# Projection stage of a decoder layer: the order of queries and output projection

### What does this kernel compute?

```python
QKV = jnp.einsum('bsd,ed->bse', X, W_in) + b_in
Q, K, V = jnp.split(QKV, 3, axis=-1)
Q = rope(Q, rot_dim)          # rot_dim = D // 2
K = rope(K, rot_dim)
A = jnp.sum(feature_map(K) * V, axis=-2)
Y = A[:, None, :] * Q
Y = jnp.einsum('bsd,ed->bse', Y, W_out) + b_out
return Y + X
# the layer: x = _layernorm(x + that)
```

### Which lines change?

TensorE does the queries of blocks 0 and 1 first, and then, for n from 2 on, the queries of n, a transpose, and the projection of n-1; the last projection stands behind the loop. The other engines follow: ScalarE's eviction of the queries and its high part of y become two functions, likewise VectorE's rotation and low part. The x of block 1 is loaded after the second weight piece and not behind the last, and the loads of the angles and of the residual rows move.

```diff
--- before.py
+++ after.py
@@ -497,28 +497,34 @@
                     for j in range(2):
                         sp.dma_start(xt_raw[:, j, :, :], x_t[bass.ds((n * 2 + j) * P, P), :]
                                      .rearrange("p (c s) -> p c s", c=C)).then_inc(x_loaded, 16)
+
+                def load_angles(n):
                     sp.wait_ge(roped, n)
                     sp.dma_start(cs[:, :, :, :], rope_cols[bass.ds(n * P, P), :]
                                  .rearrange("p (f j s) -> p f j s", f=2, j=2)).then_inc(cs_loaded, 16)
 
-                def load_rows(n):
-                    for j in range(2):
-                        t = n * 2 + j
-                        sp.wait_ge(o_read, t * 2 + 2)
-                        sp.dma_start(xr[:, :], x[bass.ds(t * P, P), :]).then_inc(xr_loaded, 16)
+                def load_rows(t):
+                    sp.wait_ge(o_read, t * 2 + 2)
+                    sp.dma_start(xr[:, :], x[bass.ds(t * P, P), :]).then_inc(xr_loaded, 16)
 
                 load_block(0)
+                load_angles(0)
                 for n in range(PIECES):
                     if n >= 2:
                         sp.wait_ge(w_lo_ready, n - 1)
                     i = n % C
                     src = w_in_t[i * P:(i + 1) * P, 0:D] if n < C else w_out_t[i * P:(i + 1) * P, :]
                     sp.dma_start(w_raw[:, n % 2, :], src).then_inc(w_loaded[n % 2], 16)
-
-                with sp.Fori(0, BLOCKS - 1) as n:
+                    if n == 1:
+                        load_block(1)
+                load_angles(1)
+                with sp.Fori(1, BLOCKS - 1) as n:
                     load_block(n + 1)
-                    load_rows(n)
-                load_rows(BLOCKS - 1)
+                    load_rows(n * 2 - 2)
+                    load_angles(n + 1)
+                    load_rows(n * 2 - 1)
+                for t in range(TILES - 4, TILES):
+                    load_rows(t)
 
             @block.scalar
             def _(act):
@@ -543,12 +549,14 @@
 
                 def queries(n):
                     act.wait_ge(y_lo_ready, n * C)
-                    act.wait_ge(o_ready, n * 4)
-                    act.wait_ge(a_ready, n + 1)
                     for i in range(C):
                         if i % 2 == 0:
                             act.wait_ge(q_ready, n * (C // 2) + i // 2 + 1)
                         act.activation(q_t[:, i, :], ps_q[:, i, :], ACT.Identity, bias=bq[:, i:i + 1]).then_inc(q_read, 1)
+
+                def scaled(n):
+                    act.wait_ge(o_ready, n * 4)
+                    act.wait_ge(a_ready, n + 1)
                     act.wait_ge(roped, n + 1)
                     act.wait_ge(q_read, n * C + C)
                     for i in range(C):
@@ -559,21 +567,31 @@
                     act.wait_ge(w_loaded[n % 2], 16 * (n // 2 + 1))
                     act.activation(w_hi[:, n // C, n % C, :], w_raw[:, n % 2, :], ACT.Copy).then_inc(w_hi_ready, 1)
                 act.wait_ge(bias_loaded, 32)
+                queries(0)
+                split(1)
                 act.wait_ge(w_lo_ready, PIECES)
                 for stored in (cols_hi_stored, cols_lo_stored):
                     act.sem_inc(stored, 16)
-                queries(0)
-                split(1)
+                scaled(0)
+                queries(1)
+                split(2)
                 columns(0)
-                with act.Fori(1, BLOCKS - 1) as n:
-                    store_columns(n * 2 - 2)
+                with act.Fori(2, BLOCKS - 1) as n:
+                    scaled(n - 1)
+                    store_columns(n * 2 - 4)
                     queries(n)
+                    columns(n * 2 - 3)
                     split(n + 1)
-                    columns(n * 2 - 1)
-                    store_columns(n * 2 - 1)
-                    columns(n * 2)
+                    store_columns(n * 2 - 3)
+                    columns(n * 2 - 2)
+                scaled(BLOCKS - 2)
+                store_columns(TILES - 6)
+                queries(BLOCKS - 1)
+                columns(TILES - 5)
+                store_columns(TILES - 5)
+                columns(TILES - 4)
+                scaled(BLOCKS - 1)
                 store_columns(TILES - 4)
-                queries(BLOCKS - 1)
                 for t in range(TILES - 3, TILES):
                     columns(t)
                     store_columns(t)
@@ -609,15 +627,16 @@
                 pool.wait_ge(half_ready, 1)
                 pool.wait_ge(bias_loaded, 32)
                 split(0)
-                with pool.Fori(0, BLOCKS - 1) as n:
-                    residual(n * 2)
+                split(1)
+                with pool.Fori(1, BLOCKS - 1) as n:
+                    residual(n * 2 - 2)
                     split(n + 1)
-                    root(n * 2)
-                    residual(n * 2 + 1)
-                    store(n * 2)
-                    root(n * 2 + 1)
-                    store(n * 2 + 1)
-                for t in range(TILES - 2, TILES):
+                    root(n * 2 - 2)
+                    residual(n * 2 - 1)
+                    store(n * 2 - 2)
+                    root(n * 2 - 1)
+                    store(n * 2 - 1)
+                for t in range(TILES - 4, TILES):
                     residual(t)
                     root(t)
                     store(t)
@@ -658,23 +677,28 @@
 
                 pe.sem_inc(o_read, 2)
                 queries(0, True)
+                queries(1)
                 pe.wait_ge(w_lo_ready, PIECES)
                 project(0, 0)
                 project(0, 1)
                 transpose(0)
-                with pe.Fori(1, BLOCKS) as n:
+                with pe.Fori(2, BLOCKS) as n:
                     queries(n)
-                    transpose(n * 2 - 1)
-                    project(n, 0)
-                    project(n, 1)
-                    transpose(n * 2)
+                    transpose(n * 2 - 3)
+                    project(n - 1, 0)
+                    project(n - 1, 1)
+                    transpose(n * 2 - 2)
+                transpose(TILES - 3)
+                project(BLOCKS - 1, 0)
+                project(BLOCKS - 1, 1)
+                transpose(TILES - 2)
                 transpose(TILES - 1)
 
             @block.vector
             def _(dve):
                 LINKS = 5
 
-                def rotate_and_split(b, n):
+                def rotate(b, n):
                     dve.wait_ge(y_lo_ready, n * C)
                     dve.tensor_copy(a_cur[:, :], a_all[:, bass.ds(b * C, C)]).then_inc(a_ready, 1)
                     dve.wait_ge(cs_loaded, n * 16 + 16)
@@ -689,6 +713,8 @@
                     dve.wait_ge(rot_chain, n * LINKS + 4)
                     dve.tensor_tensor(even, even, rot[:, 1, :, :], ALU.subtract).then_inc(rot_chain, 1)
                     dve.tensor_tensor(odd, odd, rot[:, 0, :, :], ALU.add).then_inc(roped, 1)
+
+                def scaled_lo(n):
                     for i in range(C):
                         dve.wait_ge(y_hi_ready, n * C + i + 1)
                         dve.scalar_tensor_tensor(out=y_lo[:, i, :], in0=q_t[:, i, :], scalar=a_cur[:, i:i + 1],
@@ -717,16 +743,24 @@
                     dve.wait_ge(w_hi_ready, n + 1)
                     dve.tensor_tensor(w_lo[:, n // C, n % C, :], w_raw[:, n % 2, :], w_hi[:, n // C, n % C, :],
                                       ALU.subtract).then_inc(w_lo_ready, 1)
-                rotate_and_split(0, 0)
+                rotate(0, 0)
+                scaled_lo(0)
+                rotate(0, 1)
                 residual_norm(0)
                 residual_norm(1)
                 columns_lo(0)
-                with dve.Fori(1, BLOCKS) as n:
-                    rotate_and_split(n // BPB, n)
-                    columns_lo(n * 2 - 1)
-                    residual_norm(n * 2)
-                    residual_norm(n * 2 + 1)
-                    columns_lo(n * 2)
+                with dve.Fori(2, BLOCKS) as n:
+                    scaled_lo(n - 1)
+                    rotate(n // BPB, n)
+                    columns_lo(n * 2 - 3)
+                    residual_norm(n * 2 - 2)
+                    residual_norm(n * 2 - 1)
+                    columns_lo(n * 2 - 2)
+                scaled_lo(BLOCKS - 1)
+                columns_lo(TILES - 3)
+                residual_norm(TILES - 2)
+                residual_norm(TILES - 1)
+                columns_lo(TILES - 2)
                 columns_lo(TILES - 1)
```

### Where does the old version spend its time?

How to read it: one execution, slowest core, us unless ns; L and a number is a source line. 1 busy time by engine, 2 the same in 40 slices (tenths; PEclk the granted TensorE clock), 3 DMA queues, 4 the chain that set the end, 5 groups by cost and what they waited for, 6 DMA issues and landing times. The chain is left out here.

```text
span 3337.8 us, 56498 instructions
## 1 busy us (share of the span) xinstructions
PE 3165.9 (95%) x19456; PEld 2625.0 (79%) x19456; DVE 1969.9 (59%) x3292; ACT 1103.4 (33%) x1697; POOL 1373.8 (41%) x685
## 2 busy tenths in 40 slices
PE   6999999995999999999699999999997999999997
PEld 4888888874888888888477777777775888888886
DVE  4555555453333333333566666666664888888887
ACT  3322222223212212212377777777772000000000
POOL 2654555441223223222366666666663222222221
PEclk9999999996999999999799999999998999999998
DMA  6655545544333333332666666666677111111110
GB/s 213 217 214 214 213 180 208 202 168 157 121 126 113 107 126 113 107 126 89 150 162 161 161 158 159 157 157 158 158 185 288 57 69 63 69 63 69 63 69 38
DMA packets 261890, 469.52 MB, mean 141 GB/s; under 512 B 84048, under 2 KB 150224, under 8 KB 261584
## 3 DMA queue, kind: packets, MB, share of 16 engines
q1 hardware_dynamic: 185632, 400.17, 39.4%
q10 hardware_dynamic: 71600, 51.91, 4.7%
q0 software_dynamic: 4608, 16.78, 1.3%
HBM read 308.75 MB, written 159.78 MB: 140 GB/s over the span
## 5 line engine op out<-in xcount | busy, mean ns | idle before, releaser
L949 POOL TENSOR_TENSOR at_w_lo<-at_w_full,at_w_hi 128x1152 f16<-128x1152 f32 x256 | 609.9, 2382 | 321.6 <-ACT at_w_hi L934 319.7
L1073 DVE TENSOR_REDUCE at_mx<-at_ps_m 128x1 f32<-128x512 f32 (+3 forms) x768 | 419.9, 554 | 243.0 <-PE at_ps_m L983 138.7
L930 ACT ACTIVATE at_w_full<-at_ps_s 128x512 f32<-128x512 f32 (+3 forms) x768 | 372.1, 485 | 279.7 <-PE at_ps_s L1007 185.4
L1028 PE MATMUL at_ps_o<-at_v_parts,at_w_hi 128*128 128x195 bf16 x2304 | 409.5, 248 | 1.4 <-POOL at_w_lo L949 1.4
L1030 PE MATMUL at_ps_o<-at_v_parts,at_w_lo 128*128 128x130 bf16 x2304 | 387.3, 221 | 0.0
L980 PE MATMUL at_ps_m<-at_k_twice,at_q_split 128*128 128x512 f32 (+2 forms) x768 | 309.5, 405 | 24.8 <-DMA at_k_twice<-k_hi_d 21.6
L1001 PE MATMUL at_ps_s<-at_q_split,at_k_twice 128*128 128x512 f32 (+2 forms) x768 | 321.7, 419 | 0.4 <-ACT at_w_full L930 0.2
L71 PE MATMUL pr_ps_q<-pr_xt_hi,pr_w_hi 128*128 128x256 f32 x1024 | 294.1, 287 | 28.9 <-DVE pr_w_lo L718 28.8
L1420 DVE SCALAR_TENSOR_TENSOR ff_vx<-ff_h_x,ff_w 128x1024 bf16<-128x1024 f32 x256 | 315.2, 1231 | 4.5
L934 ACT ACTIVATE at_w_hi<-at_w_full 128x1152 f16<-128x1152 f32 x256 | 298.0, 1164 | 8.1
L72 PE MATMUL pr_ps_q<-pr_xt_lo,pr_w_hi 128*128 128x256 f32 x1024 | 291.5, 285 | 0.0
(11 more groups left out here) (153 smaller groups left out, 7325.1 us busy)
## 6 DMA issues: line engine op xcount, KB each, us to landing
at_k_twice<-k_hi_d SPq DMA_DIRECT2D x128, 256.0 KB, 5.4
v_parts_d<-kv_cv_parts SPq DMA_DIRECT2D x32, 780.0 KB, 6.8
at_v_parts<-v_parts_d SPq DMA_DIRECT2D x64, 390.0 KB, 3.2
kv_xt_raw<-in_x_t SPq DMA_DIRECT2D x32, 512.0 KB, 5.8
kv_w_raw<-in_ctx_t SPq DMA_DIRECT2D x32, 512.0 KB, 6.8
kv_w_raw<-in_ctx_v SPq DMA_DIRECT2D x32, 512.0 KB, 6.8
k_hi_d<-kv_ck_hi SPq DMA_DIRECT2D x32, 512.0 KB, 2.8
k_lo_d<-kv_ck_lo SPq DMA_DIRECT2D x32, 512.0 KB, 3.0
```

The source lines that it names most:

```text
L930: act.activation(w_full[:, p, at + start:at + last], ps_s[slot % 2][:, start - first:last - first], ACT.Exp, scale=DH ** -0.5).then_inc(w_ ...
L949: pool.tensor_tensor(w_lo[:, p, :], w_full[:, p, :], w_hi[:, p, :], ALU.subtract).then_inc(w_lo_ready, 1)
L1028: pe.matmul(o_tile(i, VCOLS), w_hi[:, p, at:at + P], v_parts[:, u, j, :], start=opens, stop=False, skip_group_check=True)
L1073: dve.tensor_reduce(mx2[:, u, i, x:x + 1], ps_m[(u * M_SLOTS + slot) % 2][:, 0:min(last, (i + 1) * P) - first], AX_X, ALU.max).then_inc(m_ ...
```

### How fast was the old version?

| what | value |
|---|---|
| median of three runs | 3343.41 us (3342.08 to 3344.5) |
| profiled execution, its own time | 3339.53 us |
| span in its trace | 3337.8 us |
| TensorE busy | 3165.9 us, 95% |
| VectorE busy | 1969.9 us, 59% |
| ScalarE busy | 1103.4 us, 33% |
| GpSimd busy | 1373.8 us, 41% |
| mean granted TensorE clock | 0.977 |

### What happened to the run time?

Faster: a run takes 0.58% less time than it did.

The changed kernel takes 3325.88 us, the median of five runs (3322.35 to 3328.25), against 3343.24 us for the kernel before: a ratio of 0.9942 with a 95% interval of 0.9925 to 0.9958, so 14 to 25 us less. Its profiled execution has a span of 3324.2 us, 13.6 us under that of before.

The account below looks back on a forecast made before the run. The prediction took TensorE to bound the kernel in the projection stage. Its terms, -23.9 - 5 + 1 + 5 + 6.2 + 2.5 = -14.2, led from 3343.4 to about 3329 us; it predicted 3330 us, range 3321 to 3341.

Parts of the forecast that it names:

- The clock after the gaps: Projection stage, after the longer gaps: three drops of the granted clock, some 1.7 us each, would go: -5 us.
- all of it should go: -23.9: TensorE's 15 waits for the low part of y, from block 1 on, would vanish: -23.9 us.
- The start: Start of the projection stage: a replaced wait, +1 us, and block 1's x loaded between the weight pieces, +5 us.
- The first term: Start of the stage: the wait of 8.44 us is replaced by a 9.4 us chain for block 1's queries: +1 us.
- The term that was too large: Start of the stage: block 1's 1 MB of x goes between the weight pieces, which feed TensorE there: +5 us.
- The end: Before the last projection: tile 29's transpose brings a second wait, +6.2 us, and low-clock transposes and matmuls, about +2.5 us.
- The prediction's -14.2: Sum of all terms, for gaps, clock, start and end of the projection stage: -14.2 us, from 3343.4 to about 3329.

### Why was the prediction right, and where its sizes were off?

**The main cause.** The kernel is faster because TensorE no longer waits, between the queries and the projection of each block, for VectorE's low part of y. The 15 waits of 23.9 us fell to 0.5 us. The proof is a kernel that keeps the old order and only makes y early: ScalarE writes six of the eight high parts before it evicts the last two chunks. It removed the same waits and took 3308.22 us, 35 us less than before (ratio 0.9895), with the projection stage down from 862.1 to 830.2 us. The software pipeline reached 841.8 us in the stage and 3325.88 us in all. With either order a block takes 47.2 us once nothing waits. So the gap was all there was to win, and the pipeline won it at the price of a longer start and end.

**The clock after the gaps: right.** The prediction took three drops of the granted clock after the longer gaps, at 1.7 us each. There were three, at some 1.5 us each, and none with the gaps gone. That gaps of this size do this is shown from the other side too: with one more ScalarE instruction in the gap, the waits grew from 23.9 to 29.8 us, the clock dropped in 13 of 15 blocks and not 3, and the stage grew by 22.3 us, nearly four times what the waits did.

**What a gap costs beyond its wait: left out.** The step "all of it should go: -23.9" counted the waits as the trace states them. A projection that waits also loses its overlap with the transposes ahead of it: it starts 2.46 us after they begin with a stated wait of 1.43 us, and 0.79 us after with none. That is 0.24 us a block, 3.6 us more gain in 15 blocks.

**The start: mis-sized.** Its wait was said to cost 1 us more and the earlier load of x 5 us, 6 in all. The stage lost 3.8 us there. The first term was right: with the load put back behind the weights, and nothing else changed, the wait is 9.4 us, 1.0 more than the 8.44 of the old order. The term that was too large is the load. Without it the first transpose came 115.0 us into the stage, with it 117.9 in the changed kernel and 116.4 in the one with only its end rearranged, so it costs between 1 and 3 us and not 5. The 5 us treated the 1 MB as if it delayed the weights by nearly its whole transfer of 6.7 us; the last weights came only 1.4 to 2.1 us later.

**The end: right.** At the end a tile's transpose stands before the last projection with nothing to hide its norm; a second wait of 6.2 us with slow matmuls after it was forecast, 8.7 us together. The wait was 6.23 us, and the drain cost about 8.4. With the last low part of y ahead of the norm and the transpose behind half a projection, the end was 5.0 us shorter.

**The rest of the kernel: not foreseen.** The sum ended at the stage's border. Outside it the profiled execution lost 6.8 us. In the expert stage, whose code is the same, VectorE's idle time before one of its adds was put down to issue four times, 13.0 us in all, and TensorE's waits for VectorE's low part of the ranks rose from 1.4 to 7.1 us. That loop has five rounds and so four jumps back. The stalls were in all three kernels with the pipelined order (as changed, with the load put back, with the end rearranged) and in none of the four with the old one, and the packets of one instruction queue rose with them from 20 to 40 or 41. From TensorE's first instruction of it to the end, the expert stage took 790.5 to 792.5 us in those four kernels, and 798.9, 799.6 and 794.7 in the three. The Trainium skill, "Runtime: NRT & Kernel Launch", section "Instruction fetch mechanics", says that a taken branch to code that is no longer held forces a fetch before execution can go on. The packets and the four stalls agree with that. But 32 short instructions put ahead of that loop in VectorE's program, on the old order, brought no stall, so the cause is only argued: another shift might bring it, or something else is behind it.

**How the sum came out.** In the stage: -23.9 for the waits, -4.6 for the clock, -3.6 for the lost overlap, +3.8 at the start and +8.4 at the end are -19.9, where -20.4 was measured; 0.5 us has no name. The prediction's -14.2 for it was too small by 6, mostly for the overlap it left out and the load it priced too high. The 6.8 us lost elsewhere in the profiled execution covered that, so that the measured -17.4 (14 to 25 by the ratio's interval) lies nearer to the forecast than the terms did. The mechanism was right; that the total came so near is in part luck.

### What carries over to other kernels?

When one wait per round bounds the main engine, first ask whether its producer can begin before its whole input is there: splitting one loop of ScalarE at chunk 6 of 8 gave twice the gain of the software pipeline (35 us against 17), with no new start and end. If a pipeline is built nevertheless, price its prologue and its drain (here 3.8 and 8.4 us), give the drain its own order, and compare the traces of the stages that were not touched as well. And price a gap by the distance between the starts around it and by the clock after it, not only by the stated wait.

### What did the runs show of the hardware?

**GpSimd holds VectorE up.** Four of the old gaps were 2.1 to 2.2 us, the others 1.2 to 1.6. From the timeline of the kernel before, a short gap and a long one:

```profile
1061.66 2.35 POOL L598 TENSOR_TENSOR pr_xr<-pr_xr,pr_bo 128x1024 f32<-128x1024 f32 x1
...
1063.50 3.57 DVE L694 SCALAR_TENSOR_TENSOR pr_y_lo<-pr_q_t,pr_a_cur,pr_y_hi 128x256 fp32r<-128x256 f32 x8 [8.11 <-ACT pr_y_hi L555]
...
1064.35 0.50 PE L71 MATMUL pr_ps_o<-pr_w_hi,pr_y_hi 128*128 128x512 f32 x1 [1.43 <-DVE pr_y_lo L694]
...
1111.35 2.34 POOL L598 TENSOR_TENSOR pr_xr<-pr_xr,pr_bo 128x1024 f32<-128x1024 f32 x1
...
1114.03 0.50 PE L71 MATMUL pr_ps_o<-pr_w_hi,pr_y_hi 128*128 128x512 f32 x1 [2.24 <-DVE pr_y_lo L694]
```

In both, TensorE starts 0.34 us after GpSimd's add ends (1064.01 and 1113.69): VectorE's first low part of y, which reads two tiles of SBUF, lasted until just before and took 0.80 and 1.60 us, where the seven behind it took 0.47 each: it was held until GpSimd was done. With one more ScalarE instruction in the gap, VectorE began after GpSimd's add in most blocks, and all eight took 3.28 us, where the rows above show 3.57. The Trainium skill, "SBUF — State Buffer", section "Who interferes with whom", says that a VectorE instruction with two SBUF inputs contends with a GpSimd instruction that reads SBUF, and that the later one blocks. The traces agree. In the changed kernel it is at its clearest at the start of the stage, where one add of 0.69 us takes 5.00 while GpSimd splits x (815.56 to 820.05):

```profile
814.99 0.69 DVE L714 TENSOR_TENSOR pr_q_t<-pr_q_t,pr_rot 128x512 f32<-128x512 f32 x1
815.60 5.00 DVE L715 TENSOR_TENSOR pr_q_t<-pr_q_t,pr_rot 128x512 f32<-128x512 f32 x1
```

The pipelined order puts the eight low parts of y on top of GpSimd's residual work, and they take 6.18 us and not 3.28 (timeline of the changed kernel):

```profile
1063.49 6.18 DVE L720 SCALAR_TENSOR_TENSOR pr_y_lo<-pr_q_t,pr_a_cur,pr_y_hi 128x256 fp32r<-128x256 f32 x8
...
1063.80 1.07 POOL L614 TENSOR_SCALAR pr_xr<-pr_xr 128x1024 f32<-128x1024 f32 x1
1064.95 2.45 POOL L616 TENSOR_TENSOR pr_xr<-pr_xr,pr_bo 128x1024 f32<-128x1024 f32 x1
```

From 840 to 1520 us the low parts of y kept VectorE busy for 86.9 us and not 52.7: that is 34 of its 41 us of extra busy time, and the rest goes with the 12 more instructions in that window. It costs nothing here, as a whole query pass lies over it.

**Short gaps lower the clock, not always the same ones.** In the kernel before, the granted clock fell from 2.4 to 1.2 GHz for about 3.4 us after the waits of 2.24, 2.19 and 2.21 us, but not after one of 2.08 us; with one more ScalarE instruction in the gap it fell after 13 of 15 waits, most of them 1.92 us long, and stayed up after two of the same 1.92 us. The length of the wait alone doesn't decide it.
